# 70 products of the zero tile in place of 42 at the head of TensorE's program

## The chip, the cores and the metric

One Trainium2 chip, all 8 cores, each with 4 of the 32 sequences. No core talks to another. The time is that of the slowest core, in device microseconds (us).

## The reference

A gated cross-attention layer and then a gated mixture-of-experts layer, in fp32:

- x has 32 sequences of 256 rows and 256 columns, the context 32 of 77 rows and 128 columns.
- x = x + tanh(g_xattn) * attention(layernorm(x), context), with 16 heads of 16 columns, biases on queries, keys, values and output, softmax over 77 context rows.
- x = x + tanh(g_ffn) * ffn(layernorm(x)): one shared expert of 256 hidden columns and 8 experts of 128, silu gates; the router's softmax keeps the two largest probabilities for each row, and the experts' outputs are added with these weights.

## The kernel before, in words

Each core takes its four sequences ("batches" b = 0 to 3 in the code) through attention and feed-forward. Every engine has a program written out by hand as a list of small steps; the steps wait for each other through counting semaphores. TensorE's list is at L498 to L523: keys and values of the context for all four batches first (`keys`, `values`), then queries of batch 0, scores, attention, output projection, and so on, with batches interleaved; from `gate_up(0, 0)` on, the chunks of the feed-forward (`gate_up`, `down`) fill what is left between the attention steps of later batches.

The stretch that matters here is the head of this list. `keep_warm(n)` (L324 to L328) waits for `nought`, a 128x128 bf16 tile that VectorE clears as its first instruction (L693), and then issues n products of that tile with itself into `ps_d`. Nothing reads them: `down` overwrites the bank when its turn comes. Then `keys(0)` (L340 to L345) waits for two loads, the context `cT` (semaphore l_c) and the key weights `wk` (l_wk). These are the third and the fourth transfer that SyncE's queue issues, behind the first x and the constants. `keys(1)`, `keys(2)`, `turn_x(0)` (transposes of the normalised x, which ScalarE has ready by then), `values(0)`, `values(1)`, `queries(0)` and `keys(3)` follow. Each of them feeds a copy on ScalarE or VectorE, and then GpSimd's `keys_spread`. `scores(0, 0)` (L357 to L366) is the first step that waits for all of that.

```
def keep_warm(n):
    pe.wait_ge(w_nought, 1)
    for _ in range(n):
        mm(ps_d[:, 0:P], nought[:], nought[:], start=True, stop=True)
```

The program's list begins at the line that the diff touches:

Of the kernel before, what the change touches and what calls it, by code (L numbers as in the profile page):

```python
# [74 lines left out]
def build(nc, x, ctx_in, consts_in, bo_in, wq_in, wk_in, wv_in, wo_in, wr_in, wg_in, wu_in, wd_in, out):  # L75
    with ExitStack() as ctx:
# [153 lines left out]
        def _(sp):  # L230
# [27 lines left out]
            for n, (src, _, _) in enumerate(ffn_pieces):  # L258
                if n == 3:
                    spread_values()  # L260
                    for b in range(2, B):
                        load_batch(b)
                sp.dma_start(whole(n), src).then_inc(l_ffn[n], 16)
# [33 lines left out]
        def _(pe):  # L297
# [3 lines left out]
            def bias_through_wo():  # L301

                pe.wait_ge(w_bvr, 1)
                pe.wait_ge(l_wo, 16)
                pe.wait_ge(a_klo, 3)
                for m in range(KD):
                    last = mm(ps_gu[:, 0, 0:D], bv_rows[:, m], wo[:, m], start=(m == 0), stop=(m == KD - 1))
                last.then_inc(w_bvwo, 1)

            def turn_x(b):  # L310
                pe.wait_ge(a_xh, b + 1)
                if b == 0:
                    pe.wait_ge(l_consts, 16)
                elif b == 1:
                    pe.wait_ge(a_qlo, QG)
                else:
                    pe.wait_ge(f_cT, b - 1)
                for k in range(KD):
                    for t in range(TPB):
                        last = nc.tensor.transpose(ps_a[:, k * S + t * P:k * S + (t + 1) * P],  # L320
                                                   xh[:, t, k * P:(k + 1) * P], ident)
                last.then_inc(a_xTp, 1)
# [7 lines that stand above are left out]
            def queries(b):  # L330
                pe.wait_ge(a_xT, b + 1)
                if b == 0:
                    pe.wait_ge(l_wq, 16)
                for m in range(KD):
                    for k in range(KD):
                        last = mm(ps_a[:, m * S:(m + 1) * S], wq[:, k, m * P:(m + 1) * P], xT[:, k],  # L336
                                  start=(k == 0), stop=(k == KD - 1))
                last.then_inc(a_q, 1)

            def keys(g):  # L340

                pe.wait_ge(l_c, 16)
                pe.wait_ge(l_wk, 16)
                mm((ps_gu if g // 2 else ps_s)[:, g % 2, 0:B * LK], wk[:, g], cT[:].rearrange("p b k -> p (b k)"),  # L344
                   start=True, stop=True).then_inc(a_k, 1)  # L345

            def values(h):

                pe.wait_ge(l_c, 16)
                if h == 0:  # L350
                    pe.wait_ge(l_wv, 16)
                bank = ps_c if h else ps_b
                for b in range(2 * h, 2 * h + 2):
                    last = mm(bank[0:LK, (b % 2) * D:(b % 2 + 1) * D], cT[:, b], wv[:], start=True, stop=True)
                last.then_inc(a_v, 1)

            def scores(b, s):  # L357
                t, g = s // QG, s % QG
                if t == 0:
                    pe.wait_ge(a_qlo, QG * b + g + 1)  # L360
                    pe.wait_ge(a_kbd, QG * b + g + 1)
                if b > 0 or s > 1:
                    pe.wait_ge(a_exp, NSTEP * b + s - 1)
                for n in range(2):
                    last = mm(ps_s[:, s % 2, 0:HALF], qs[:, g, t * P:(t + 1) * P], kbd[:, n, g], start=(n == 0), stop=(n == 1))  # L365
                last.then_inc(a_s, 1)  # L366

            def turn_p(b, t, c):

                pe.wait_ge(a_exp, NSTEP * b + 2 * KD * t + (2 if c == 0 else 4))  # L370
                if c == 2:
                    pe.wait_ge(a_pT[0], TPB * b + t + 1)
                elif c == 1 and t == 1:
                    pe.wait_ge(a_on, TPB * b + 1)
                elif c == 0 and t == 1:
                    pe.wait_ge(a_pT[2], TPB * b + 1)
                elif c == 1:
                    pe.wait_ge(*((a_x1, b) if b > 0 else (a_vn, 2)))
                else:
                    pe.wait_ge(*((a_oT, b) if b > 0 else (a_vn, 1)))  # L380
                for n in range(NB - 1 if c < 2 else KD):
                    m, i = (c, n) if c < 2 else (n, NB - 1)
                    rows = P if i < NB - 1 else REST
                    last = nc.tensor.transpose(p_bank(c)[0:rows, n * P:(n + 1) * P],  # L384
                                               pr[:, t, m, i * P:i * P + rows], ident)
                last.then_inc(a_pTp, 1)
# [108 lines left out]
                if n_ch < NCH * B - 1:  # L495
                    last.then_inc(f_y, 1)

            keep_warm(42); keys(0); keys(1); keys(2); turn_x(0); values(0); values(1); queries(0); keys(3)  # L498
            scores(0, 0); scores(0, 1); bias_through_wo(); scores(0, 2); scores(0, 3); turn_p(0, 0, 0); turn_x(1)
            scores(0, 4); turn_p(0, 0, 1); scores(0, 5); turn_p(0, 0, 2); queries(1); scores(0, 6); scores(0, 7)  # L500
            attend(0, 0); scores(1, 0); turn_p(0, 1, 0); turn_p(0, 1, 1); turn_p(0, 1, 2); scores(1, 1)
# [546 lines left out]
```

## Time and profile before

| what | us |
|---|---|
| time, median of 3 runs | 177.66 (177.54 to 177.72) |
| span of the profiled execution, slowest core (core 3) | 175.6 |
| span of the profiled execution, all cores | 172.0 to 175.6 |
| PE busy, core 3 | 163.1 |
| VectorE, ScalarE, GpSimd busy, core 3 | 97.0, 99.9, 110.8 |

The span runs from the first to the last instruction of a core. The profiled execution has no device time of its own in the record, only spans; the median of the runs is 2.1 us above its slowest span (177.66 - 175.6). PE is TensorE's matmul side; the profile says little of a matmul's true end, so starts are read and not ends. The granted clock is given as a share of 2.4 GHz: 1.00 is 2.4 GHz, 0.50 is 1.2 GHz. Where the record of the clock begins late on a core, the view shows 1.00 ahead of it, and the pace of the instructions has to be looked at instead.

### The profile page before, as it was taken

The page shows a single profiled execution, that of the slowest core. Times are in us where ns is not written, and L with a number is a line of the kernel's source. Part 1 is how long each engine was busy: PE and PEld are TensorE (multiplying, and loading weights), DVE is VectorE, ACT ScalarE, POOL GpSimd, SP SyncE. Part 2 cuts the span into 40 slices and gives each one's busy share as a digit, 9 for nine tenths or more (in the row PEclk, how much of TensorE's full clock was granted, in tenths as well). Part 3 has the DMA queues.
Part 4 walks back from the last instruction along what each step waited for, and adds up shares of the span by engine and source line. Part 5 has one row for each costly group of instructions (what it writes and reads, how often), then busy time and mean ns, then how long its engine had stood idle before and what let it go on. Part 6 is the DMA issues. An engine that isn't in the chain of part 4 may idle for free.

```text
span 175.6 us, 3693 instructions; the slowest of 8 cores (172.0 to 175.6 us)
## 1 busy us (share of the span) xinstructions
PE 163.1 (93%) x1238; PEld 153.6 (87%) x1238; DVE 97.0 (55%) x298; ACT 99.9 (57%) x298; POOL 110.8 (63%) x142
## 2 busy tenths in 40 slices
PE   7598788877999999999999999999999999999993
PEld 7466478756898998999999999999999999999993
DVE  2044868958559288258458527266646462364342
ACT  2235999998936397686565674943317425333440
POOL 8528254999994239997760984343617857688550
PEclk9999999999999999999999999999999999999999
DMA  5996117800000240000250100000061100710001
GB/s 91 252 296 232 40 33 231 301 36 0 0 4 0 49 196 2 6 2 0 32 213 0 60 0 4 2 0 4 2 241 30 33 0 2 243 52 7 4 0 60
DMA packets 6109, 12.11 MB, mean 69 GB/s; under 512 B 709, under 2 KB 3916, under 8 KB 5580
## 3 DMA queue, kind: packets, MB, share of 16 engines
q1 hardware_dynamic: 6092, 11.89, 21.5%
q8 instruction: 10, 0.16, 0.4%
q14 instruction: 7, 0.06, 0.1%
HBM read 10.47 MB, written 1.08 MB: 66 GB/s over the span
## 4 chain that ended last, share of the span: by engine, by line
PE 71%; ACT 8%; DMA 8%; DVE 7%; issue 3%; SPq 1%; POOL 0%; DVEq 0%; ACTq 0%; POOLq 0%
PE ps_gu L466 30%; PE ps_d L490 13%; PE ps_c L397 7%; ACT pr L585 4%; DMA ffn_whole<-coef_scratch 4%; PE ps_c L416 3%; DMA wk<-in_wk 3%; PE ps_s L365 3%; PE ps_c L384 2%; PE ps_a L336 2%; PE ps_s L490 2%; PE ps_b L384 2%; ACT qs L575 1%; PE ps_s L344 1%; DVE wg L858 1%
## 5 line engine op out<-in xcount | busy, mean ns | idle before, releaser
L972 POOL TENSOR_TENSOR h<-hf,h 128x256 fp32r<-128x256 f32 x38 | 27.8, 736 | 15.3 <-ACT h L638 15.0
L466 PE MATMUL ps_gu<-x2T,wg 128*128 128x256 f32 x240 | 36.5, 287 | 0.3 <-issue 0.3
L466 PE MATMUL ps_gu<-x2T,wu 128*128 128x256 f32 x240 | 35.3, 282 | 0.0
L585 ACT ACTIVATE pr<-ps_s,mx 128x77 f32<-128x77 f32 x128 | 30.8, 338 | 6.9 <-DVE mx L737 6.5
L466 PEld LDWEIGHTS ps_gu<-x2T,wg 128*128 128x128 f32 x240 | 31.4, 189 | 0.6 <-issue 0.5
L466 PEld LDWEIGHTS ps_gu<-x2T,wu 128*128 128x128 f32 x240 | 31.6, 188 | 0.0
L490 PE MATMUL ps_d<-wd,h 128*128 128x256 f32 x210 | 31.5, 286 | 0.0
L967 POOL TENSOR_TENSOR hf<-hf,ffn_whole 128x256 f32<-128x256 f32 x32 | 23.3, 736 | 9.4 <-DVE hf L838 6.4
L623 ACT ACTIVATE ffn_whole<-ps_gu 128x256 f32<-128x256 f32 x31 | 11.9, 385 | 29.6 <-PE ps_gu L466 29.6
L490 PEld LDWEIGHTS ps_d<-wd,h 128*128 128x128 f32 x210 | 27.6, 189 | 0.1
L950 POOL TENSOR_TENSOR kbd<-kt,consts 128x616 fp32r<-128x616 f32 x16 | 19.5, 1221 | 11.4 <-DVE kt L721 7.3
L830 DVE SCALAR_TENSOR_TENSOR ffn_whole<-ffn_whole,ps_gu 128x256 f32<-128x256 f32 x31 | 13.0, 420 | 21.1 <-ACT ffn_whole L623 21.0
L838 DVE TENSOR_TENSOR hf<-ps_gu,ffn_whole 128x256 f32<-128x256 f32 x40 | 16.9, 423 | 11.6 <-POOL ffn_whole L959 9.8
L397 PE MATMUL ps_c<-vbd,pT 128*128 128x136 f32 (+1 forms) x160 | 20.1, 279 | 1.5 <-DVE pT L747 1.5
L397 PEld LDWEIGHTS ps_c<-vbd,pT 128*128 128x128 f32 (+1 forms) x160 | 19.2, 189 | 2.0 <-DVE pT L747 2.0
L638 ACT CAST h<-hf 128x256 fp32r<-128x256 f32 x40 | 16.0, 404 | 5.7 <-PE ps_s L490 2.4
L737 DVE TENSOR_REDUCE mx<-ps_s 128x4 f32<-128x308 f32 x32 | 15.1, 473 | 7.4 <-PE ps_s L365 6.9
L365 PE MATMUL ps_s<-kbd,qs 128*128 128x308 f32 x64 | 15.6, 336 | 2.3 <-ACT pr L585 1.5
L959 POOL TENSOR_TENSOR ffn_whole<-ffn_whole 128x256 f32<-128x256 f32 x9 | 6.6, 730 | 13.1 <-ACT ffn_whole L628 12.9
L365 PEld LDWEIGHTS ps_s<-kbd,qs 128*128 128x128 f32 x64 | 9.8, 189 | 4.9 <-DVE qs L730 3.1
L730 DVE SCALAR_TENSOR_TENSOR qs<-ps_a,consts,qs 64x256 fp32r<-64x256 f32 x16 | 7.7, 483 | 6.8 <-ACT qs L575 6.3
L575 ACT ACTIVATE qs<-ps_a,consts 64x256 fp32r<-64x256 f32 x16 | 7.5, 468 | 3.6 <-PE ps_a L336 3.3
(110 smaller groups left out, 243.9 us busy)
## 6 DMA issues: line engine op xcount, KB each, us to landing
ffn_whole<-coef_scratch SPq DMA_DIRECT2D x4, 1024.0 KB, 5.5
ffn_whole<-in_wg SPq DMA_DIRECT2D x2, 640.0 KB, 8.0
ffn_whole<-in_wu SPq DMA_DIRECT2D x2, 640.0 KB, 9.3
ffn_whole<-in_wd SPq DMA_DIRECT2D x2, 640.0 KB, 10.1
x<-in_x SPq DMA_DIRECT2D x4, 256.0 KB, 3.1
out<-x SPq DMA_DIRECT2D x3, 256.0 KB, 2.2
wk<-in_wk SPq DMA_DIRECT2D x1, 256.0 KB, 5.4
wq<-in_wq SPq DMA_DIRECT2D x1, 256.0 KB, 5.5
```

The costliest lines, as they stand in the source:

```text
L365: last = mm(ps_s[:, s % 2, 0:HALF], qs[:, g, t * P:(t + 1) * P], kbd[:, n, g], start=(n == 0), stop=(n == 1))
L397: last = mm(ps_c[:, m * VW:(m + 1) * VW], pT[0:rows, t, at], vbd[0:rows, i, :, m, b], start=(i == 0), stop=(i == NB - 1))
L466: last = mm(ps_gu[:, n_ch % 2, at:at + S], w2[:, w, k, c * P:(c + 1) * P], x2T[:, b % 2, a, k], start=(n == 0), stop=(n == 3 * KD - 1))
L490: last = mm(d_cols(b, t), h2[:, n_ch % HBUF, a, t * P:(t + 1) * P], wd[:, w, column_of(b, m)], start=(m == 0 and n == 0 and (t == 0 or b = ...
L585: last = nc.scalar.activation(pr[:, t, m, at:at + LK], ps_s[:, s % 2, j * LK:(j + 1) * LK], ACT.Exp, bias=mx[:, s, j:j + 1])
L638: nc.scalar.copy(h2[:, n_ch % HBUF, 0], hf[:, n_ch % HBUF]).then_inc(f_hhi, 1)
L737: V.tensor_reduce(mx[:, s], ps_s[:, s % 2, 0:HALF].rearrange("p (j k) -> p j k", j=HPS), AX.X, ALU.max, negate=True).then_inc(a_mx, 1)
L830: V.scalar_tensor_tensor(sg[:, c], th[:, c], 1.0, ps_gu[:, c, 0:S], ALU.add, ALU.mult).then_inc(f_sg_dve, 1)
L838: V.tensor_tensor(hf[:, n_ch % HBUF], ps_gu[:, c, S:2 * S], sg[:, c], ALU.mult).then_inc(f_h, 1)
L950: G.tensor_tensor(kbd[:, :, g].rearrange("p n (j k) -> p n j k", j=HG), kt[:, b, :, g].unsqueeze(2).broadcast_to([P, 2, HG, LK]), key_mask ...
L967: G.tensor_tensor(v, v, coef_rows[b % 2][:, column_of(b, m) - NSH], ALU.mult).then_inc(f_hc, 1)
L972: G.tensor_tensor(h2[:, n_ch % HBUF, 1], hf[:, n_ch % HBUF], f32(h2[:, n_ch % HBUF, 0]), ALU.subtract).then_inc(f_hlo, 1)
```

## The change

In TensorE's list the first step, `keep_warm(42)`, becomes `keep_warm(70)`: 28 more products of the zero tile (and their 28 weight loads) between the clearing of the tile and the wait of `keys(0)`. All else is unchanged.

```
-            keep_warm(42); keys(0); keys(1); keys(2); turn_x(0); values(0); values(1); queries(0); keys(3)
+            keep_warm(70); keys(0); keys(1); keys(2); turn_x(0); values(0); values(1); queries(0); keys(3)
```

## Rows read from the trace of the kernel before

**Rows 1.** Spans and granted clock of the eight cores

```profile
core 0: 173.6 us, clock 0.990
core 1: 172.0 us, clock 1.000
core 2: 173.9 us, clock 0.990
core 3: 175.6 us, clock 1.000
core 4: 173.6 us, clock 0.990
core 5: 172.1 us, clock 1.000
core 6: 173.9 us, clock 0.990
core 7: 173.2 us, clock 0.990
```

**Rows 2.** Page: busy time and share of the span, by engine

```profile
PE 163.1 (93%) x1238; PEld 153.6 (87%) x1238; DVE 97.0 (55%) x298; ACT 99.9 (57%) x298; POOL 110.8 (63%) x142
```

**Rows 3.** PE in order of time, core 3: start, length, what, idle before

```profile
0.99 4.66 PE L328 MATMUL ps_d<-nought 128*128 128x128 bf16 x42 [0.99 <-DVE nought L693]
7.69 2.39 PE L344 MATMUL ps_s<-cT,wk 128*128 128x308 f32 x4 [2.04 <-DMA wk<-in_wk]
...
17.36 1.00 PE L365 MATMUL ps_s<-kbd,qs 128*128 128x308 f32 x3 [0.55 <-DVE qs L730]
```

**Rows 4.** PE in order of time, core 1

```profile
0.99 4.65 PE L328 MATMUL ps_d<-nought 128*128 128x128 bf16 x42 [0.99 <-DVE nought L693]
7.46 1.27 PE L344 MATMUL ps_s<-cT,wk 128*128 128x308 f32 x4 [1.83 <-DMA wk<-in_wk]
...
14.22 1.15 PE L365 MATMUL ps_s<-kbd,qs 128*128 128x308 f32 x4 [0.55 <-DVE qs L730]
```

**Rows 5.** PE in order of time, core 5

```profile
7.82 1.27 PE L344 MATMUL ps_s<-cT,wk 128*128 128x308 f32 x4 [2.17 <-DMA wk<-in_wk]
...
14.58 1.15 PE L365 MATMUL ps_s<-kbd,qs 128*128 128x308 f32 x4 [0.56 <-DVE qs L730]
```

**Rows 6.** PE in order of time, core 0

```profile
0.99 3.91 PE L328 MATMUL ps_d<-nought 128*128 128x128 bf16 x42 [0.99 <-DVE nought L693]
7.84 2.39 PE L344 MATMUL ps_s<-cT,wk 128*128 128x308 f32 x4 [2.94 <-DMA wk<-in_wk]
...
16.05 1.15 PE L365 MATMUL ps_s<-kbd,qs 128*128 128x308 f32 x4 [0.56 <-DVE qs L730]
```

**Rows 7.** PE in order of time, core 4

```profile
0.99 4.13 PE L328 MATMUL ps_d<-nought 128*128 128x128 bf16 x42 [0.99 <-DVE nought L693]
7.12 1.72 PE L344 MATMUL ps_s<-cT,wk 128*128 128x308 f32 x4 [2.00 <-DMA wk<-in_wk]
```

**Rows 8.** Stretches of core 0: length, PE busy, instructions, granted clock, DMA

```profile
4.00:5.00 1.00, 0.90 (x16) 1.00 0.54 84
...
8.00:10.00 2.00, 2.00 (x4) 0.50 0.93 277
...
11.00:12.00 1.00, 1.00 (x8) 1.00 0.95 323
```

**Rows 9.** The same view of core 3

```profile
12.00:13.00 1.00, 1.00 (x3) 1.00 1.01 300
13.60:14.20 0.60, 0.60 (x5) 1.00 0.94 307
```

**Rows 10.** The same view of core 5

```profile
14.00:17.40 3.40, 2.02 (x10) 1.00 0.72 253
```

**Rows 11.** Chain that ended last, core 3, in order of time

```profile
58.57 7.40 DMA ffn_whole<-coef_scratch
```

## The prediction

> **What bounds the kernel now.** The first view is the one of all cores [rows 1], because the time is that of the slowest. The eight cores run the same program on the same amount of data, and yet they fall into three groups: 172.0 and 172.1 us (cores 1 and 5), 173.2 to 173.9 us (cores 0, 2, 4, 6 and 7), and 175.6 us (core 3) alone. The last sets the time. The second view is the busy time: on core 3 PE is busy for 93% of the span, far ahead of every other engine [rows 2]. So what delays PE at the head has hardly any slack behind it in which to vanish. The third view is PE in order of time on a core of each group, and there the groups part in the first microseconds. Everywhere the 42 products start at 0.99. Then PE sits idle until the load of wk lands, and goes on with the four products of `keys(0)` and `keys(1)`. These take 2.39 us on core 3 [rows 3] and on core 0 [rows 6], but 1.27 us on core 1 [rows 4] and on core 5 [rows 5]: the same instructions, half the pace. The fourth view, by stretches, names the reason on core 0: during 8 to 10 us the granted clock is 0.50, that is 1.2 GHz, and by 11 us it is 1.00 again, with 8 instructions in a microsecond in place of 2 [rows 8]. On core 3 the clock column shows 1.00 all along, which the pace contradicts: 3 instructions in the microsecond from 12 to 13, 5 in the 0.6 us from 13.6 [rows 9]. I read that core by its pace: slow until about 13.6.
>
> What the slow clock costs can be read at the first `scores`. From the start of the keys it comes 6.76 us later on core 5 (14.58 - 7.82) and on core 1 (14.22 - 7.46), 8.21 us later on core 0, 9.67 us later on core 3 [rows 3 to 6]. So the slow stretch costs core 0's kind 1.45 us and core 3 2.91 us, and the spans differ by about as much: 173.6 against 172.1 is 1.5, 175.6 against 172.1 is 3.5 [rows 1].
>
> Why one core is fast and another slow is seen in the products themselves. Core 0 ran 16 of them in 0.90 us between 4 and 5 us, 0.056 us each [rows 8]; on core 3 the 42 took 4.66 us, 0.111 us each [rows 3]. Core 0's 3.91 us [rows 6] are then 28 at 0.111 and 14 at 0.056, so its clock rose near 0.99 + 28 x 0.111 = 4.1. It was fast, then fell again during a pause of 2.94 us. Core 4 did the same with a pause of 2.00 us [rows 7]. Cores 1 and 5 ran all 42 slowly (core 5's ended at 7.82 - 2.17 = 5.65 like those of cores 1 and 3), and were fast when they resumed 1.83 and 2.17 us later [rows 4, 5]: their clock rose at the very end of the products or just behind it, and held. Core 3 ran all 42 slowly, had a pause of 2.04 us and resumed slowly: the products ended before its clock had risen.
>
> **The change part by part.** It adds 28 products and 28 weight loads on PE's own queue, in front of the wait of `keys(0)`. Nothing is removed or moved, no wait is added, no queue but PE's is touched, and the bank that they write is free until the feed-forward. The weight loads run beside the products (the 0.111 and 0.056 us each hold both), so they cost nothing of their own.
>
> Length of the addition: 28 x 0.056 = 1.57 us at the fast clock, 28 x 0.111 = 3.11 us at the slow one. These are the two ends. On each kind of core:
> - Core 0's kind: the clock has risen by 4.1 us, so the addition is fast. It ends at 4.90 + 1.57 = 6.47, 1.37 us before wk lands at 7.84; on core 4 it ends at 5.12 + 1.57 = 6.69, 0.43 us before 7.12 [rows 6, 7]. So the products cost nothing, hidden by the load of wk, and the pause shrinks from 2.94 and 2.00 us to less than the 2.17 us that core 5's clock survived. I take it that the clock holds, and the kind gains the 1.45 us.
> - Cores 1 and 5: the rise came about when the 42 ended, so the addition runs fast and ends at 5.65 + 1.57 = 7.22, ahead of 7.46 and 7.82. No change.
> - Core 3: the question is when its clock rises if the work goes on. The rows bound it: core 0's rose 3.1 us after its products began (4.1 - 0.99) and 3.2 us after its keys began (11.0 - 7.84); core 3's rose only 5.9 us after its keys began (13.6 - 7.69). Between 3.1 and 5.9 us after 0.99 is 4.1 to 6.9; the low end is excluded, since its 42 were all slow until 5.65. With the late end, 5.9 / 0.111 = 53 products are slow and 17 fast, 17 x 0.056 = 0.95, and they end at 6.9 + 0.95 = 7.85, 0.16 us behind the 7.69 at which wk is there. I take this late end, as it is what that same core showed. The keys then start at 7.85 in place of 7.69, but fast: the first `scores` comes at 7.85 + 6.76 = 14.61 in place of 17.36, 2.75 us earlier.
>
> 14.61 is core 5's 14.58 but for 0.03, and core 5 ended at 172.1. So the sum for the slowest core is 175.6 - 172.1 = 3.5 us. Of these, 2.75 are the head, and the other 0.7 is what core 3 lost later beside its kind, partly in a transfer of the coefficients of 7.40 us that stands on its chain of waits [rows 11]. I don't count on all of it coming back. With eight cores of one kind the slowest of them counts, and the five cores of the middle kind lie 0.7 us apart [rows 1]: half of that, rounded down to 0.2 or 0.3, goes on top of the 172.1, which makes a slowest span of about 172.3.
>
> The program has no use for a fast clock that PE can't use, so I looked at what comes next. On core 5, which is the pattern for all, PE is busy for 2.02 of the 3.40 us from 14 to 17.4 [rows 10], the thinnest stretch of the head, and its clock stayed up there. Cores 1 and 5 reached it at different moments and both came through.
>
> Times against spans: the median of the runs, 177.66, is 2.1 us above the profiled slowest span, 175.6. This assumes that in the timed runs too the slowest core was of core 3's kind. The three runs lie within 0.18 us, which fits one kind in all of them. Forecast: 172.3 + 2.1 = **174.4 us**, 1.8% less.
>
> **A rule that speaks against the change.** Core 3's 42 products ran for 4.66 us and core 1's for 4.65 us [rows 3, 4], and only core 1 came out fast. The Trainium skill ("TensorE: Matmul & The Clock Gate", section "What's actually happening") says that the rise is a matter of a stretch of time with sustained activity, not of a number of matmuls, with a transition that varies from start to start. Read as a plain budget of time, two equal stretches give equal clocks, and more products beyond the budget would only cost time; that is the third rival below. The trace agrees with the varying transition and not with the plain budget.
>
> **The rivals.**
> 1. One core still comes to its keys slowly. A clock can fall in a pause that another survives: core 4's fell in 2.00 us, core 5's held in 2.17 [rows 5, 7], so the length of the pause alone doesn't decide. If one of eight cores is of the middle kind still, its 173.9 us and the 2.1 give 176.0. The same time comes out, by another way, if the timed runs were not set by core 3's kind: 172.3 + (177.66 - 173.9) = 176.1. For it: core 4. Against it: by the sums above no pause is longer than 1.4 us after the change (core 0's), and the narrow spread of the runs.
> 2. No change: another core of core 3's kind is left in each execution, because its clock needs still longer. 177.7. Against it: 5.9 us is the longest that the rows show, and a rise that late (at 6.9) still finds products running, until 7.85.
> 3. Slower: the clock rises no earlier for the added products, and they hold back the load's consumer. On a core whose products are slow to the end, they end at 0.99 + 70 x 0.111 = 8.76, that is 1.07 us behind the 7.69 of core 3. If the keys then run slowly too, that comes on top: 177.66 + 1.07 = 178.7. It decides from the point where the rise comes later than the end of the products; a rise between 7.69 and 8.76 still leaves a gain of 2.91 - 1.07 = 1.8, or 175.8. For it: core 3's slow stretch of 5.9 us behind a start. Against it: cores 1 and 5 rose during or just behind their 42.
>
> **How the numbers follow.** The forecast has a chance of 0.76, rival 1 of 0.13, rival 2 of 0.04, rival 3 of 0.07, of which 0.02 end at 175.8, on the faster side. The forecast's own range is 173.9 (all eight like core 5 with nothing on top, 172.0 + 2.1 = 174.1, and the runs' spread) to 174.9 (the late 0.5 of core 3 stays). To hold 8 in 10 it reaches to rival 1: 173.9 to 176.1. A difference of 0.2%, 0.36 us, is about what a measurement of this kernel can tell from none. Faster by more: 0.76 + 0.13 + 0.02 = 0.91; the same 0.04; slower 0.05.
>
> **What would show it.** Right, if on every core the four products of `keys(0)` and `keys(1)` take about 1.27 us, the granted clock shows no 0.50 between 7 and 12 us, the products end between 6.4 and 7.9, the idle time before the keys is under 1.4 us, the first `scores` starts near 14.6 on all eight, and the spans lie within 0.7 us of each other near 172.1. Wrong, if a core shows 2.39 us for these four (rivals 1 and 2), if its products end at 8.7 with the keys right behind them (rival 3), or if the heads are fast and the spans are not: then the gain was given back further on, most likely at the coefficients' transfers, with eight cores asking at the same time.

## The result, and the profile after

The changed kernel takes 175.7 us in the median of 11 runs, the kernel before in the same session 177.54 us; the ratio is 0.9914, with a 95% interval of 0.9886 to 0.9942. (Executions in which a die was disturbed and ran at a lower clock throughout are left out of this ratio and of every count below.) The kernel is faster, by 0.9% where 1.8% was forecast, and the interval does not reach 1. Run twice more it gave 0.9879 (0.9835 to 0.9922) and 0.9890 (0.9812 to 0.9968).

The first view again is that of all cores. It answers to [rows 1]:

```profile
core 0: 173.8 us, clock 0.990
core 1: 171.9 us, clock 1.000
core 2: 171.7 us, clock 1.000
core 3: 172.0 us, clock 1.000
core 4: 172.3 us, clock 1.000
core 5: 172.4 us, clock 1.000
core 6: 172.9 us, clock 1.000
core 7: 173.0 us, clock 1.000
```

Seven of the eight cores lie between 171.7 and 173.0, 1.3 us apart where the prediction asked for 0.7 around 172.1. One lies at 173.8, at a mean clock of 0.990, and sets the time: 175.91 us for this execution, 2.1 above its span. PE's line of the page answers to [rows 2]:

```profile
PE 162.7 (94%) x1266; PEld 154.2 (89%) x1266; DVE 97.1 (56%) x298; ACT 100.1 (58%) x298; POOL 111.0 (64%) x142
```

PE in order of time, on core 6 (the last to have its products done) and on core 0 (the slowest), each with its 70 products of the zero tile (called "the products" below), the four matmuls of `keys(0)` and `keys(1)` ("the keys"), and the first `scores`. They answer to [rows 3 to 6]; the number in brackets is the idle time before:

```profile
0.99 6.49 PE L328 MATMUL ps_d<-nought 128*128 128x128 bf16 x70 [0.99 <-DVE nought L693]
8.31 1.27 PE L344 MATMUL ps_s<-cT,wk 128*128 128x308 f32 x4 [0.83 <-DMA wk<-in_wk]
...
15.06 1.15 PE L365 MATMUL ps_s<-kbd,qs 128*128 128x308 f32 x4 [0.56 <-DVE qs L730]
```

```profile
0.99 5.87 PE L328 MATMUL ps_d<-nought 128*128 128x128 bf16 x70 [0.99 <-DVE nought L693]
7.93 1.27 PE L344 MATMUL ps_s<-cT,wk 128*128 128x308 f32 x4 [1.07 <-DMA wk<-in_wk]
...
14.69 1.15 PE L365 MATMUL ps_s<-kbd,qs 128*128 128x308 f32 x4 [0.55 <-DVE qs L730]
```

The head is as forecast. The 70 products take 5.87 us on core 0 and 6.49 on core 6, where 42 took up to 4.66 [rows 3]; they end at 6.86 and 7.48. The keys take 1.27 us on these two and 1.27 or 1.28 on all eight cores, against 2.39 on core 3 and core 0 before. The first `scores` comes 6.76 us after the keys' start on core 0 (14.69 - 7.93) and 6.75 on core 6. Core 0's head is then as good as any, and its span is not.

Where core 0 lost its time is seen 20 us later, ahead of and in `out_proj(0)`, the output projection of batch 0 (L416). PE in order of time on core 0, between the end of `attend(0, 1)` and the end of `out_proj(0)`, then the same core by stretches (length, PE busy, instructions, granted clock, DMA):

```profile
32.55 0.52 PE L365 MATMUL ps_s<-kbd,qs 128*128 128x308 f32 x2
33.46 0.65 PE L406 MATMUL ps_b<-consts,on 128*128 128x128 f32 x4 [0.39 <-DVE on L759]
33.98 0.55 PE L365 MATMUL ps_s<-kbd,qs 128*128 128x308 f32 x2
35.29 3.62 PE L416 MATMUL ps_c<-wo,oT 128*128 128x256 f32 x8 [0.76 <-ACT oT L600]
```

```profile
32.00:35.20 3.20, 2.02 (x12) 1.00 0.18 69
35.60:38.80 3.20, 3.20 (x9) 0.50 0.00 0
39.00:40.00 1.00, 1.00 (x10) 1.00 0.00 0
```

From 32.00 to 35.20 PE is busy for 2.02 us only: it waits 0.39 us for VectorE ahead of `turn_o(0)` and 0.76 us for ScalarE ahead of `out_proj(0)`, and a little elsewhere. Then the granted clock is 0.50, 1.2 GHz, from 35.6 to 38.8, and 1.00 again at 39. The eight products of `out_proj(0)` take 3.62 us. On core 3 of the same execution, which kept its clock, they take 2.00:

```profile
35.16 2.00 PE L416 MATMUL ps_c<-wo,oT 128*128 128x256 f32 x8 [0.76 <-ACT oT L600]
```

The difference of 1.62 us is about that of the spans, 173.8 against 172.0. So the change did what it says at the head, and the time was then set by another fall of the clock.

Before the change most cores never met that stretch as it is now. The same 3.2 us in the kernel before, on core 3 (slow head) and on core 5 (fast head), and then in the changed kernel on core 3, which kept its clock:

```profile
32.00:35.20 3.20, 2.60 (x20) 1.00 0.84 307
```

```profile
32.00:35.20 3.20, 1.93 (x12) 1.00 0.01 3
```

```profile
32.00:35.20 3.20, 1.92 (x12) 1.00 0.22 80
```

In the kernel before, PE is busy for 2.60 to 2.69 us of these 3.20 on the six cores with a slow head, and for 1.93 us on cores 1 and 5. With 70 products six of the eight cores lie between 1.92 and 2.04 us, and cores 6 and 7, whose keys start last, at 2.39 and 2.56. The cure of the head thus opens the stretch on nearly every core. My reading is that a late PE finds the results that it waits for ready; the busy times are what is shown. It doesn't always make the clock fall: core 3 was as thin as core 0 and kept it.

Counted over the 19 runs of the changed kernel (three sessions), 19 of 152 cores have a mean clock of 0.990. A fall at the head leaves the same 0.990 (core 0 in [rows 1]), so the figure counts falls and does not place them; profiles place four of the 19, all behind 34.8 us. Their spans are 172.6 to 174.0, in the median 173.6, about 1.5 us above the 172.1 to 172.2 that is the median of the rest. In 12 of the 19 runs such a core is the slowest, and those runs take 175.38 to 176.04 us; the other 7 take 174.37 to 175.29.

### The profile page after: what moved, and what is told of

Read it like the earlier page. It is cut to its first block, busy times and chain, and to the rows that moved or that the text cites. A ratio compares the mean times of both kernels' runs of the same rounds, so it can differ in the third digit from the quotient of the medians.

```text
span 173.8 us, 3749 instructions; the slowest of 8 cores (171.7 to 173.8 us)
## 1 busy us (share of the span) xinstructions
PE 162.7 (94%) x1266; PEld 154.2 (89%) x1266; DVE 97.1 (56%) x298; ACT 100.1 (58%) x298; POOL 111.0 (64%) x142
## 4 chain that ended last, share of the span: by engine, by line
PE 77%; ACT 8%; DVE 7%; DMA 3%; issue 3%; SPq 1%; DVEq 0%; ACTq 0%
PE ps_gu L466 32%; PE ps_d L490 14%; PE ps_c L397 7%; PE ps_c L416 5%; ACT pr L585 4%; PE ps_s L365 3%; DMA wk<-in_wk 3%; PE ps_a L336 3%; PE ps_c L384 2%; PE ps_s L490 2%; PE ps_b L384 2%; ACT qs L575 1%; DVE wg L858 1%; DVE pT L747 1%; PE ps_a L428 1%
## 5 line engine op out<-in xcount | busy, mean ns | idle before, releaser
L416 PE MATMUL ps_c<-wo,oT 128*128 128x256 f32 x32 | 9.3, 442 | 0.8 <-ACT oT L600 0.8
```

The source lines that it names most:

```text
L416: last = mm(ps_c[:, t * D:(t + 1) * D], oT[:, m, t * P:(t + 1) * P], wo[:, m], start=(m == 0), stop=(m == KD - 1))
```

## The experiments

**The theories.** A: the head is cured, and what is missing is the later fall in the thin stretch ahead of `out_proj(0)` (32 to 35.2 us), which hits about one core in eight. B: something in the head still sets the slowest core. C: a fall moves on to another thin stretch when the first is filled. D: any additional work on PE helps, wherever it is.

**The changed kernel again (h70_again, h70_third).** No edit. They are the yardsticks: the changed kernel run beside the versions of the first and of the third session.

> The changed kernel itself, as the yardstick of this call. Theory A (the head is cured on every core, and what is left of the loss is one later fall of the clock in the thin stretch ahead of out_proj(0), on one or two cores of eight): ratio about 0.991, runs at 175.4 to 176.0 where some core has a mean clock of 0.99 and a span of 173.2 to 173.9, and at 174.4 to 174.8 where none has. Theory B (something in the head still sets the slowest core): the spans of 173 and more stand on cores with a mean clock of 1.00.

> The changed kernel once more, as the yardstick of this call: about one core in eight at a mean clock of 0.99 and 173.2 to 173.9 us, ratio 0.988 to 0.991, median 175.3 to 175.8.

The ratios are 0.9879 and 0.9890. In h70_third two cores of the profiled execution, 2 and 7, have a mean clock of 0.990. Core 7 and, for comparison, core 0, in the same stretch:

```profile
35.60:38.80 3.20, 3.20 (x9) 0.51 0.00 0
```

```profile
35.60:38.80 3.20, 3.20 (x20) 1.00 0.00 0
```

9 instructions against 20 in 3.2 us. In h70_again it is core 2, after the same pause of 0.76 us. All five falls behind the keys that profiles caught (one of the changed kernel in each of two sessions, two in the third, one of the version with 56 products) begin between 34.8 and 35.6 us. B asked for slowest cores at a full clock; all 12 runs above 175.3 us have a core at 0.990 as the slowest. That alone doesn't rule B out, since a fall at the head can leave 0.990 too. What speaks against it are the three profiles, in which all 24 cores have fast keys (1.25 to 1.28 us), and the fillers below, which change nothing at the head. h70_again also shows the late end of the products: on its core 1 they last from 0.99 to 7.83 us, with no idle time ahead of the keys.

**Filling the thin stretch (h70_fill, h70_fill_again, h70_fill12).**

```diff
-            attend(0, 1); scores(1, 2); turn_o(0); scores(1, 3); out_proj(0); scores(1, 4); turn_p(1, 0, 0)
+            attend(0, 1); scores(1, 2); keep_warm(5); turn_o(0); scores(1, 3); keep_warm(12); out_proj(0); scores(1, 4); turn_p(1, 0, 0)
```

> 70 products at the head, and 17 more in PE's idle time ahead of turn_o(0) (5) and of out_proj(0) (12). Theory A: the later fall goes, no core is at 173.2 or more with a clock of 0.99, times 174.3 to 174.8, ratio to the kernel before about 0.984. Theory B: as the changed kernel, 0.991. Theory C (the fall only moves to another thin stretch): as the changed kernel too, but the profile shows the 0.50 at another place than 35 us.

> The 70 and the 17 fillers (5 ahead of turn_o(0), 12 ahead of out_proj(0)) once more. Theory A: again no core at 0.99, times 174.1 to 174.8, ratio 0.984, about 1 us below the changed kernel of the same call. If the first result was chance: one core in eight at 0.99 here too.

> 70 at the head and only the 12 fillers ahead of out_proj(0). If the idle 0.76 us ahead of out_proj(0) is what tips the clock: as with all 17, no core at 0.99, 174.4 us. If the 5 ahead of turn_o(0) are needed as well: some cores at 0.99, fewer than one in eight, and times between 174.4 and 175.6.

The third has only the 12. These added products are called fillers. Measured: h70_fill 174.15 to 174.72 us in 5 runs, ratio 0.9847 (0.9800 to 0.9895); again 174.56 to 174.86 in 3 runs, 0.9858 (0.9787 to 0.9929); with 12 alone 174.48 and 174.60, too few for a ratio. None of the 80 cores of these ten runs has a clock of 0.990, where one in eight would be ten. PE on core 3 of h70_fill, with the fillers (L328) in the gaps:

```profile
32.53 0.45 PE L328 MATMUL ps_d<-nought 128*128 128x128 bf16 x5
33.05 0.66 PE L406 MATMUL ps_b<-consts,on 128*128 128x128 f32 x4
33.57 0.55 PE L365 MATMUL ps_s<-kbd,qs 128*128 128x308 f32 x2
33.96 0.84 PE L328 MATMUL ps_d<-nought 128*128 128x128 bf16 x12
34.89 1.99 PE L416 MATMUL ps_c<-wo,oT 128*128 128x256 f32 x8
```

The 12 take 0.84 us and `out_proj(0)` follows them at once, at its fast 1.99 us. In the profile of h70_fill PE is busy for 2.90 to 3.03 us of the 3.20 on all cores. A and not C: no other stretch gives way in these runs. Whether the 12 alone are enough isn't shown: none of their 16 cores fell where two would be expected, which chance gives in 12% of cases ((7/8)^16).

**As many products in another place (h70_else).**

```diff
-            attend(0, 0); scores(1, 0); turn_p(0, 1, 0); turn_p(0, 1, 1); turn_p(0, 1, 2); scores(1, 1)
-            attend(0, 1); scores(1, 2);
+            attend(0, 0); scores(1, 0); turn_p(0, 1, 0); keep_warm(10); turn_p(0, 1, 1); turn_p(0, 1, 2); scores(1, 1)
+            keep_warm(7); attend(0, 1); scores(1, 2);
```

> 70 products at the head and 17 more, as many as in the version with fillers, but in PE's idle time ahead of turn_p(0,1,1) (10) and of attend(0,1) (7), at 27 to 30 us, not at the thin stretch ahead of out_proj(0). Theory A (the fall comes from the thin stretch itself, 32 to 35.5 us, and only work inside it prevents it): as the changed kernel, about one core in eight has a mean clock of 0.99 and 173.2 to 173.9 us, ratio 0.988 to 0.991. Theory D (17 products anywhere between the keys and out_proj(0) help): as the fillers, no core at 0.99, ratio 0.984.

4 of 32 cores are at 0.990, one in eight as without them, at 173.3 to 173.8 us. In its profile the stretch is as thin as without them, 1.91 to 2.06 us of 3.20; no core of that execution fell, so the four falls are counted and not placed. The four runs take 174.69 and 174.88 without such a core, 175.52 and 175.84 with one as the slowest. The ratio of 0.9860 (0.9808 to 0.9912) has too wide an interval to tell A from D; the count speaks for A, since the same 17 products in the thin stretch leave none (0 of 64 cores in h70_fill and h70_fill_again).

**Only the later fillers, with the old head (h42_fill).** The edit of h70_fill, with 42 at the head.

> 42 products at the head as before, with the same 17 later. Theory A: the head's loss of a core of the slowest kind (2.9 us at the first scores) is there and sets the time, so the fillers alone change nothing: ratio 0.998 to 1.002, spans up to 175.6. Theory B or any theory in which the later fall stands by itself on the slowest core: ratio 0.99.

Ratio 1.0009 (0.9974 to 1.0044): nothing. In its profiled execution three cores of the all-cores view are

```profile
core 1: 174.2 us, clock 0.990
core 2: 171.5 us, clock 1.000
core 3: 173.9 us, clock 0.990
```

The record of the clock has its only half-rate stretch ahead of 13 us on cores 1 and 3, none behind it. With the old head most runs are set by cores whose spans are 175 us and more (core 3 in [rows 1] is one), while a later fall makes a core no later than 174.0. So the old head hides all that the fillers can give.

**Fewer and more at the head (h56, h100, h0).** `keep_warm(56)`, `keep_warm(100)`, and no call at all, in place of `keep_warm(70)`.

> 56 products at the head. A core whose clock rises at 4.1 ends them at 0.99 + 28 x 0.111 + 28 x 0.056 = 5.7 and then pauses for 1.4 to 2.7 us until wk is there. If what the 70 do is to shorten that pause, some cores still fall ahead of the keys: spans to 173.9, no core of 175 and more, times 175.8 to 176.2, ratio 0.991 to 0.993, and more cores at 0.99 than the 16 of 128 of the changed kernel. If the products only have to last until the clock has risen: as the changed kernel in the count of cores at 0.99.

Two runs, 176.21 and 176.38 us, too few for a ratio, with 5 of 16 cores at 0.990. Its profile shows both kinds of fall. On core 5 the 56 products end at 6.22 and leave a pause of 1.85 us; the clock falls during the keys, which take 1.99 us (core 4 does the same behind a pause of 1.93 us, with 2.23 us for the keys):

```profile
0.99 5.23 PE L328 MATMUL ps_d<-nought 128*128 128x128 bf16 x56 [0.99 <-DVE nought L693]
8.07 1.99 PE L344 MATMUL ps_s<-cT,wk 128*128 128x308 f32 x4 [1.85 <-DMA wk<-in_wk]
```

```profile
8.00:9.00 1.00, 0.93 (x3) 0.75 0.90 224
9.00:11.00 2.00, 2.00 (x6) 0.50 0.99 282
```

On core 2 the keys are fast and the clock falls behind 35 us, as with 70 (0.50 from 35.6 to 38.8).

The 56 took 5.23 us where 56 at 0.111 us each would take 6.2, so the clock had risen before they ended. So it isn't enough that the products last until the clock has risen; what follows them counts too, and the 70 shorten the pause to 1.07 us on core 0.

> 100 products at the head. At 0.056 us each the 30 more end 1.7 us later than the 70, between 8.5 and 9.2 us, behind the landing of wk at 7.3 to 8.4. Theory A: every core's keys start about 1 us late and the slowest core by 0.5 to 1 us, ratio about 0.995, so half of the gain is gone. If the head had slack (a later wait absorbs the delay): as the changed kernel, 0.991.

Ratio 0.9964 (0.9935 to 0.9993), where 0.995 was expected: of the 1.2% that h70_again gained in the same session, 0.4% is left. On core 6 the products last until 9.6 us and nothing is idle ahead of the keys:

```profile
0.99 8.61 PE L328 MATMUL ps_d<-nought 128*128 128x128 bf16 x100 [0.99 <-DVE nought L693]
9.44 1.26 PE L344 MATMUL ps_s<-cT,wk 128*128 128x308 f32 x4
```

The cores at a full clock have a median span of 172.9, 0.7 above those of h70_again: what the head loses there comes back at the end. 17 of 88 cores are at 0.990. Where they fell isn't shown, as the profiled execution has none of them; in it the stretch from 32 to 35.2 us is fuller than with 70 on seven of the eight cores (2.31 to 2.69 us busy), so the place may be another.

> No product of the zero tile at all. Every core's keys start cold at 7.1 to 8.4, as on core 3 of the kernel before, so all eight spans lie at 174.5 to 176 and the slowest at 175.5 to 176.3: times 177.5 to 178.3, ratio 1.000 to 1.005. The 42 then bought next to nothing for the slowest core, though they helped most cores. Rival: the 42 buy the slowest core 1 us and more, ratio 1.007 and above.

Ratio 0.9996 (0.9963 to 1.0030), 177.7 us in the mean of 11 runs against 177.8 of the kernel before. Core 3, which set its profiled execution:

```profile
8.66 2.39 PE L344 MATMUL ps_s<-cT,wk 128*128 128x308 f32 x4 [8.66 <-DMA wk<-in_wk]
...
14.67 1.89 PE L336 MATMUL ps_a<-xT,wq 128*128 128x256 f32 x8
```

2.39 us for the keys' four products, and 6.0 us from their start to the first of `queries(0)`, against 3.80 on core 0 of the changed kernel (7.93 to 11.73). The median core has a span of 174.25, that of the kernel before in the same session 173.8, that of the changed kernel 172.2: the 42 products gave the median core 0.45 us and the slowest nothing. One of the 88 cores is at 0.990. In the profile all eight have a full stretch from 32 to 35.2 us (2.68 to 2.94 us busy), which fits that the later fall comes to cores with a fast head.

**In between (h63_fill, h56_fill).** 63 and 56 at the head, with the 17 fillers.

> 63 at the head and the 17 fillers. 7 products fewer end the head 0.4 us earlier. If 70 make a core late whose wk lands first: up to 0.2 us faster than with 70, ratio 0.983. If the pause ahead of the keys grows too long on some core, as with 56 (2 cores of 8 in its profile): some cores at 0.99, ratio 0.99.

> 56 at the head and the 17 fillers. Theory A: if the head is cured by 56 as well, 174.4 us, ratio 0.984; if the pause ahead of the keys still lets some cores fall, as the 56 alone, since the head then sets the slowest core: 0.991 to 0.993.

63: 174.38 to 174.91 us in 4 runs, ratio 0.9855 (0.9798 to 0.9911), no core of 32 at 0.990. It can't be told from 70. 56: a single run, 174.3 us; inconclusive. The 14 runs with 63 or 70 at the head and fillers behind (h70_fill twice, h70_fill12, h63_fill) lie at 174.15 to 174.91, with a median of 174.57; of the 19 runs of the changed kernel 5 lie there, and their median is 175.55 (175.29 for the 9 in the sessions of the fillers). Of the versions run here, 63 or 70 with the fillers are the fastest by these times; the intervals of their ratios overlap with that of the changed kernel alone.

## Why the prediction was half right

- **What bounds the kernel now**: held. The clock at the head parted the groups of cores, PE had hardly any slack, and h0 and h100 put prices on both sides.
- **The products themselves**: held. Slow 0.111 and fast 0.056 us; ends at 6.4 to 7.9 forecast, 6.86 and 7.48 shown here, 7.83 the latest seen.
- **The keys**: held on all eight cores, 1.27 or 1.28 us, with a pause under 1.4 us (1.07 on core 0; one core of a later profile had 1.57 and kept its clock). Rival 3, that the products hold back the keys and the time, is in part what 100 products do (the keys wait for them, at the fast clock); 70 don't make the kernel slower.
- **The first `scores` near 14.6**: 14.69 on core 0, 15.06 on core 6. The 6.76 us are right to 0.01; the start follows wk's landing, which was at 8.31 on core 6, later than any in [rows 3 to 7].
- **"I looked at what comes next"**: this is the step that failed. It took the stretch from 14 to 17.4 us, with 2.02 us of 3.40 busy [rows 10], as the thinnest of the head, looked no further, and concluded from two cores that came through that all would. The stretch from 32 to 35.2 was busy for 1.93 us of 3.20 on the same core 5, about the same share; it was not named, and it is where the clock falls. The sum took every core to end like core 5, at 172.1, and so counted nothing for a fall that only cores with a fast head meet: it costs such a core 1.5 us, and 19 of 152 cores have it. Cores 1 and 5 coming through is what one expects of two cores when seven in eight do, and says nothing of eight in eight: if each falls independently with one in eight, some core falls in 1 - (7/8)^8 = 66% of the runs; 14 of 19 had one (74%). The sign that the prediction named for this, fast heads and slow spans, came; what was found behind it is the clock at 35 us, and not the coefficients' transfers that it held most likely.
- **Rival 1** had about the right time, 176.0 us, by the wrong mechanism (a fall ahead of the keys; that happened with 56). That the measured 175.7 us lies near it, and inside the range that had been stretched to reach it, is luck.
- **The 0.2 on top of 172.1** was small. The 7 runs without a fallen slowest core have a median of 174.8, a span of some 172.7: 0.6 on top. With the fillers the median is 174.57, 0.4 on top by the same sum; that is within 0.2 us of the 174.4 forecast, which was the time of a kernel without the later fall.
- **The time that the runs of before have**: taken as one kind, from three runs within 0.18 us. Over 39 runs of three sessions it is a mixture: 14 with a slowest core at a full recorded clock like core 3 (176.7 to 177.5 us), 5 with 0.990 (176.2 to 176.6), 20 with about 0.98 (177.2 to 178.8), a kind that the profile of before doesn't hold. By its clock it has twice the slow time of the 0.990 kind; no profile caught one, so where it lies stays open. It isn't the later fall on top of one at the head, as it stays when the fillers are there (4 of 72 cores in h42_fill, 27 of 312 without them). With 70 products none of 152 cores has it.
- **The plain budget of time**: the rule read so, by which 70 would only cost 1.07 us, didn't come true. The trace agrees with the Trainium skill ("TensorE: Matmul & The Clock Gate", section "What's actually happening") on the transition that varies from start to start: in the profiled execution above the cores end the same 70 products up to 0.6 us apart.

The Trainium skill ("TensorE: Matmul & The Clock Gate", section "A second HAM failure mode: psum-queue depth-cycling") tells of a bf16 kernel that cycles through PSUM banks, whose TensorE idled often and briefly between groups of matmuls and whose clock went back and forth between its two levels. The trace agrees as far as short pauses go: the longest ahead of the fall on core 0 is 0.76 us. It fell once here, and not again and again.

That the thin stretch causes the fall is shown, by the fillers inside (0 of 112 cores, with the 63) against none (19 of 152) and the same number outside (4 of 32). That the 0.76 us ahead of `out_proj(0)` are enough for it by themselves is not shown. Nor is why one core in eight falls there and the others, equally thin, do not.

## What to carry to other kernels

When the time is the maximum over cores, the cure of one loss uncovers the next kind of slow core, and an event that spares seven cores in eight still sets most runs. The slow head had even kept PE's later pauses filled, and the cure opened them. Read not only the slowest core but the clock of all, and in the cores that finish first look at every stretch in which PE pauses again and again, not only at the first: they show what the others will meet once they are cured. Idle time of PE ahead of a wait is free room for products that nobody reads, as long as they end before the wait does: with the 17 fillers the median went from 175.55 to 174.57 (in the two sessions that have both, from 175.29), most of what the 28 at the head had fallen short of the forecast.

## What was not expected of the hardware

The clock fell on core 0 after a stretch with 2.02 us of 3.20 busy and no pause above 0.76 us, and it did not fall on any profiled core in the head's stretch with 2.02 of 3.40. Nor did it fall on core 3 of the same execution, with 1.92 of 3.20. Busy time in the view does not tell one from the other. And a pause of 1.85 us behind 56 products let it fall, where pauses of 1.83 and 2.17 behind 42 had not [rows 4, 5].
